# Selective-scan recurrence: five of sixteen states per sequence get their drive from ScalarE in transposed form, and GpSimd's share goes from six states to four

## The edit

Sequences 0 and 1 keep the six GpSimd states. From sequence 2 on, GpSimd drives four states (1, 4, 7, 11), and five (2, 5, 8, 13, 15) are "flipped": TensorE turns dt*u and B of the sequence once so that time lies on the partitions, ScalarE makes the drive as eight 128x128 products with a column of the turned B as the scale, and TensorE turns the eight blocks back into pb, where the scan reads them with no product on VectorE. The turned dt*u takes one of the two bb buffers, so GpSimd's drives have one bb left, and its loads are issued one unit later; the drives lie in ex and rl, which the softplus uses too. The store of the mixed output to xm2 moves from state 15 to state 0 of the next sequence, its TensorE part one state later. The bookkeeping of the semaphore counts is left out below.

```diff
-        POOLED = (1, 4, 7, 9, 12, 14)
-        NP = len(POOLED)
+        FIRST_FLIP = 2
+        POOLED = [(1, 4, 7, 9, 12, 14)] * FIRST_FLIP + [(1, 4, 7, 11)] * (NSEQ - FIRST_FLIP)
+        FLIPPED = [()] * FIRST_FLIP + [(2, 5, 8, 13, 15)] * (NSEQ - FIRST_FLIP)
...
-        bb = [sb(f"bb_{i}", [DI, L]) for i in range(2 if NP else 0)]
-        dbu = [sb(f"dbu_{i}", [DI, L]) for i in range(NDB if NP else 0)]
+        bb = [sb(f"bb_{i}", [DI, L]) for i in range(2)]
+        dbu = [sb(f"dbu_{i}", [DI, L]) for i in range(NDB)]
...
+        dtu_t, drive_t = bb[1], [ex, rl]
+        b_t = [sb(f"b_t{i}", [128, 128]) for i in range(2)]
...
+        def pe_flip_b(pe, s):
+            pe.wait_ge(px_free[1], freed(s, 1) + 1)
+            pe.wait_ge(bcf_done, 2 * s + 2)
+            for j in range(L // 128):
+                last = nc.tensor.transpose(px[1][:, NS * j:NS * j + NS], bcf[0:NS, j * 128:j * 128 + 128], cst[0:NS, IDN:IDN + NS])
+            last.then_inc(px_full[1], 1)
+
...
+        def pe_flip_dtu(pe, s, h):
+            pe.wait_ge(px_free[h], freed(s, h) + 2 + h)
+            pe.wait_ge(dtu_done, 2 * s + h + 1)
+            for j in range(0, HALF, 128):
+                last = nc.tensor.transpose(px[h][:, j:j + 128], dtu[s % 2][:, h * HALF + j:h * HALF + j + 128], ident)
+            last.then_inc(px_full[h], 1)
...
             atleast(pe, scan_done, u - 1)
+            if flipped(u):
+                t = flip_count(u)
+                pe.wait_ge(flip_drive, t + 1)
+                for j in range(0, L, 128):
+                    last = nc.tensor.transpose(pb[u % 2][:, j:j + 128], drive_t[t % 2][:, j:j + 128], ident)
+                last.then_inc(b_full, 1)
+                return
             for h in range(2):
                 last = nc.tensor.matmul(pb[u % 2][:, half(h)], w["sel"][:, n, :], bc3[q % 2][:, half(h)], start=True, stop=True)
             last.then_inc(b_full, 1)
...
                         if n == 7:
+                            if h and q + 1 >= FIRST_FLIP:
+                                pe_flip_b(pe, q + 1)
+                            else:
+                                pe_dt(pe, q + 1, h)
+                        if n == 8 and h and q + 1 >= FIRST_FLIP:
                             pe_dt(pe, q + 1, h)
+                        if n == 13 and q + 1 >= FIRST_FLIP:
+                            pe_flip_dtu(pe, q + 1, h)
                         if n == 9 + h:
                             pe_dt_add(pe, q + 1, h)
                     if n == 1:
                         pe_gate(pe, q, h)
                     if q % 2 == 0 and q > 0:
-                        if n == 13 and h == 0:
+                        if n == 14 and h == 0:
                             pe_out_early(pe, q // 2 - 1)
-                        if n == 14 and h == 0:
+                        if n == 15 and h == 0:
                             pe_out_late(pe, q // 2 - 1)
                     if n == 5 and h == 0:
                         pe_skip(pe, q)
-                if u == NS + 13:
+                if u == NS + 14:
...
+            if s > FIRST_FLIP:
+                used = max(n for n in FLIPPED[s - 1] if n < 9)
+                act.wait_ge(b_full, own_count(NS * (s - 1) + used) + 1)
...
+        def act_flip_b(act, s):
+            act.wait_ge(px_full[1], full(s, BT, 1))
+            atleast(act, flip_drive, flip_count(NS * (s - 1)))
+            nc.scalar.activation(b_t[s % 2][:, :], px[1][:, 0:128], ACT.Copy).then_inc(flip_in, 1)
+            act.wait_ge(flip_in, 3 * (s - FIRST_FLIP) + 1)
+            act.sem_inc(px_free[1], 1)
+
+        def act_flip_dtu(act, s, h):
+            act.wait_ge(px_full[h], full(s, FLIP, h))
+            atleast(act, flip_drive, flip_count(NS * s))
+            nc.scalar.activation(dtu_t[:, half(h)], px[h][:, :], ACT.Copy).then_inc(flip_in, 1)
+            act.wait_ge(flip_in, 3 * (s - FIRST_FLIP) + h + 2)
+            act.sem_inc(px_free[h], 1)
+
+        def act_flip_drive(act, u):
+            if u >= UNITS or not flipped(u):
+                return
+            q, n = divmod(u, NS)
+            t = flip_count(u)
+            if t >= 2:
+                behind = next(v for v in range(u - 1, -1, -1) if flipped(v) and flip_count(v) == t - 2)
+                act.wait_ge(b_full, own_count(behind) + 1)
+            if n > 10 and q < LAST:
+                for h in range(2):
+                    act.wait_ge(px_full[h], full(q + 1, ADD, h))
+            for j in range(L // 128):
+                last = nc.scalar.activation(drive_t[t % 2][:, j * 128:j * 128 + 128], dtu_t[:, j * 128:j * 128 + 128], ACT.Identity,
+                                            scale=b_t[q % 2][:, NS * j + n:NS * j + n + 1])
+            last.then_inc(flip_drive, 1)
...
-                    if q % 2 == 0 and q > 0 and n == 15:
-                        act_out(act, q // 2 - 1, h)
+                    if q % 2 and q > 1 and n == 0:
+                        act_out(act, (q - 1) // 2 - 1, h)
+                if n == 7 and FIRST_FLIP <= q + 1 < NSEQ:
+                    act_flip_b(act, q + 1)
+                act_flip_drive(act, u + 2)
+                if n == 13 and FIRST_FLIP <= q + 1 < NSEQ:
+                    for h in range(2):
+                        act_flip_dtu(act, q + 1, h)
...
+            if c < 2 and call == IN:
+                act.wait_ge(scan_done, NS * LAST)
...
                 dve.wait_ge(b_full, k + 1)
-                nc.vector.tensor_tensor(pb[u % 2][:, :], pb[u % 2][:, :], dtu[q % 2][:, :], ALU.mult).then_inc(dbu_done, 1)
-                dve.wait_ge(dbu_done, k + 1)
+                if not flipped(u):
+                    nc.vector.tensor_tensor(pb[u % 2][:, :], pb[u % 2][:, :], dtu[q % 2][:, :], ALU.mult).then_inc(dbu_done, 1)
+                    dve.wait_ge(dbu_done, product_count(u) + 1)
...
-            pool.wait_ge(bb_in[k % 2], 16 * (k // 2 + 1))
+            pool.wait_ge(bb_in, 16 * (k + 1))
             pool.wait_ge(dtu_done, 2 * q + 2)
             if k >= NDB:
                 v = next(v for v in range(u - 1, -1, -1) if pooled(v) and pool_count(v) == k - NDB)
                 pool.wait_ge(scan_done, v + 1)
-            nc.gpsimd.tensor_tensor(dbu[k % NDB][:, :], bb[k % 2][:, :], dtu[q % 2][:, :], ALU.mult).then_inc(pooled_done, 1)
+            nc.gpsimd.tensor_tensor(dbu[k % NDB][:, :], bb[0][:, :], dtu[q % 2][:, :], ALU.mult).then_inc(pooled_done, 1)
...
-            atleast(sp, pooled_done, k - 1)
-            sp.dma_start(bb[k % 2][:, :], scr[q % 2, n:n + 1, :].broadcast_to((128, L))).then_inc(bb_in[k % 2], 16)
+            atleast(sp, pooled_done, k)
+            sp.dma_start(bb[0][:, :], scr[q % 2, n:n + 1, :].broadcast_to((128, L))).then_inc(bb_in, 16)
...
-            for u in range(3):
+            for u in range(2):
...
-                sp_b(sp, u + 3)
+                sp_b(sp, u + 2)
```

More of the change, by code:

```diff
@@ L447, in build_all @@
         c_in = [sem(f"c_in{i}") for i in range(NCC)]
-        bb_in = [sem(f"bb_in{i}") for i in range(2)]
+        bb_in = sem("bb_in")
+        flip_in, flip_drive = sem("flip_in"), sem("flip_drive")
         ident, xs = w["cst"][:, IDN:IDN + 128], w["xs"]
+        dtu_t, drive_t = bb[1], [ex, rl]
+        b_t = [sb(f"b_t{i}", [128, 128]) for i in range(2)]
         ones = w["sel"][0:1, 0, :]
@@ L458, in pooled, with flipped, flip_count, product_count @@
         def pooled(u):
-            return u % NS in POOLED
+            return u % NS in POOLED[u // NS]
+        def flipped(u):
+            return u % NS in FLIPPED[u // NS]
         def pool_count(u):
-            return NP * (u // NS) + sum(1 for n in POOLED if n < u % NS)
+            return sum(1 for v in range(u) if pooled(v))
+        def flip_count(u):
+            return sum(1 for v in range(u) if flipped(v))
+        def product_count(u):
+            return own_count(u) - flip_count(u)
         def own_count(u):
@@ L468, in outs_before, with pieces, full, full_gate @@
             return max(0, (q - 1) // 2)
-        X, GATE, BC, BHI, BMID, DT, ADD = range(1, 8)
-        def full(s, piece):
+        X, GATE, BC, BHI, BMID, BT, DT, ADD, FLIP = range(9)
+        def pieces(s, h):
             if s == 0:
-                return {X: 1, DT: 2, ADD: 3}[piece]
-            return 3 + 7 * (s - 1) + outs_before(s - 1) + piece
+                return [X, DT, ADD]
+            if s < FIRST_FLIP:
+                return [X, GATE, BC, BHI, BMID, DT, ADD]
+            return [X, GATE, BC, BHI, BMID] + ([BT] if h else []) + [DT, ADD, FLIP]
+        def full(s, piece, h):
+            order = pieces(s, h) if s < NSEQ else [X, GATE]
+            return sum(len(pieces(v, h)) for v in range(s)) + outs_before(s - 1) + order.index(piece) + 1
         def bc_at(s, h):
             return px[h][:, :] if s else pb[1][:, h * HALF:(h + 1) * HALF]
[L481 to L491, removed]
+        def full_gate(q, h):
+            return full(q + 1, GATE if q < LAST else X, h)
+        def full_out(b, h):
```

(57 more changed lines are left out.)

## The computation

```python
u = jax.nn.silu((xc + conv_b[:, None]).transpose(0, 2, 1))
x_dbl = u @ W_x.T
dt = jax.nn.softplus(x_dbl[..., :dt_rank] @ W_dt.T + b_dt)
Bs = x_dbl[..., dt_rank:dt_rank + D_STATE]        # 16 states
Cs = x_dbl[..., dt_rank + D_STATE:]
A = -jnp.exp(A_log)

def step(h, inp):                                  # over 1024 time steps
    dt_t, B_t, C_t, u_t = inp
    dA = jnp.exp(dt_t[..., None] * A)
    h = dA * h + (dt_t * u_t)[..., None] * B_t[:, None, :]
    return (h, jnp.einsum('bdn,bn->bd', h, C_t))
```

## The kernel as it stood

| | before |
|---|---|
| time, median of 3 (lowest to highest) | 717.32 us (717.18 to 717.47) |
| the profiled execution's own time | 718.52 us |
| its span | 716.7 us |
| busy TensorE matmul | 614.1 us (86%) |
| busy VectorE | 584.4 us (82%) |
| busy ScalarE | 415.6 us (58%) |
| busy GpSimd | 451.3 us (63%) |
| granted TensorE clock, mean | 0.965 |

### One profiled run, no edit

How to read it: one execution, slowest core, us unless ns; L and a number is a source line. 1 busy time by engine, 2 the same in 40 slices (tenths; PEclk the granted TensorE clock), 3 DMA queues, 4 the chain that set the end, 5 groups by cost and what they waited for, 6 DMA issues and landing times.

```text
span 716.7 us, 10857 instructions
## 1 busy us (share of the span) xinstructions
PE 614.1 (86%) x3688; PEld 264.5 (37%) x3717; DVE 584.4 (82%) x622; ACT 415.6 (58%) x643; POOL 451.3 (63%) x240
## 2 busy tenths in 40 slices
PE   7889869779877978987888787988888979999996
PEld 3322213212222222222222213456655336777761
DVE  5799999999999999999999998455554548777754
ACT  4878677668567666864775752444545424444531
POOL 7599999999999999999999998600001200000002
PEclk9989999999999999999999999999999999999999
DMA  3776678686666666666676661000000000000001
GB/s 103 222 259 210 227 256 276 222 269 240 222 236 216 233 216 232 219 228 226 247 246 221 238 211 62 1 1 1 2 12 2 1 19 1 1 3 1 2 1 63
DMA packets 32106, 101.18 MB, mean 141 GB/s; under 512 B 6821, under 2 KB 7342, under 8 KB 32046
## 3 DMA queue, kind: packets, MB, share of 16 engines
q1 hardware_dynamic: 30806, 99.48, 41.0%
q10 hardware_dynamic: 920, 0.81, 0.4%
q0 software_dynamic: 320, 0.13, 0.1%
HBM read 94.64 MB, written 2.10 MB: 135 GB/s over the span
## 4 chain that ended last, share of the span: by engine, by line
PE 40%; DVE 23%; issue 19%; ACT 11%; POOL 2%; DMA 1%; DVEq 1%; SPq 0%; ACTq 0%; POOLq 0%
DVE hh_all L1589 10%; DVE pb L1584 8%; PE py L235 7%; PE pb L198 6%; PE px L258 5%; PE py L771 4%; POOL hc L1896 2%; ACT da L1281 2%; PE pb L1001 2%; PE px L800 2%; PE pb L759 2%; DVE dtu_all L1563 1%; ACT px L1220 1%; PE px L718 1%; PE px L248 1%
## 5 line engine op out<-in xcount | busy, mean ns | idle before, releaser
L1896 POOL TENSOR_TENSOR hc<-hh_all,cc 128x1024 f32<-128x1024 f32 x128 | 299.0, 2360 | 6.1 <-DVE hh_all L1589 4.6
L1589 DVE TENSOR_TENSOR_SCAN hh_all<-da,pb 128x1024 f32<-128x1024 f32 x80 | 182.9, 2287 | 5.0 <-ACT da L1281 2.0
L1910 POOL TENSOR_TENSOR yg<-w_xs 128x512 f32<-128x512 f32 x10 | 12.6, 1266 | 232.9 <-DVE w_xs L1723 141.4
L771 PE MATMUL py<-hc,w_cst 64*64 64x512 f32 x1024 | 150.2, 648 | 9.8 <-DVE yg L1600 9.6
L1907 POOL TENSOR_TENSOR dbu<-bb,dtu_all 128x1024 f32<-128x1024 f32 x48 | 113.4, 2362 | 4.7 <-DMA bb<-scr 4.7
L1589 DVE TENSOR_TENSOR_SCAN hh_all<-pb,dbu 128x1024 f32<-128x1024 f32 x48 | 108.9, 2269 | 1.7 <-DVE dtu_all L1563 1.7
L1584 DVE TENSOR_TENSOR pb<-pb,dtu_all 128x1024 f32<-128x1024 f32 x80 | 97.1, 1214 | 2.6 <-DVE dtu_all L1563 0.7
L759 PE MATMUL pb<-bc,w_sel 128*128 128x512 bf16 x137 | 47.1, 415 | 57.3 <-DVE hh_all L1589 55.3
L1281 ACT ACTIVATE pb<-dt_all,w_aneg 128x1024 f32<-128x1024 f32 x48 | 53.6, 1116 | 66.1 <-DVE hh_all L1589 65.7
L1281 ACT ACTIVATE da<-dt_all,w_aneg 128x1024 f32<-128x1024 f32 x80 | 89.8, 1138 | 2.7 <-DVE dt_all L1570 1.8
L771 PEld LDWEIGHTS py<-hc,w_cst 64*64 64x64 f32 x1024 | 31.7, 138 | 82.2 <-issue 49.4
(11 more groups left out here) (312 smaller groups left out, 1000.7 us busy)
## 6 DMA issues: line engine op xcount, KB each, us to landing
cc<-scr SPq DMA_DIRECT2D x128, 512.0 KB, 4.3
bb<-scr SPq DMA_DIRECT2D x48, 512.0 KB, 5.0
w_xs<-w_xm SPq DMA_DIRECT2D x8, 256.0 KB, 5.9
w_xs<-hc SPq DMA_DIRECT2D x6, 256.0 KB, 3.8
scr<-bcf SPq DMA_DIRECT2D x8, 128.0 KB, 4.5
out<-yg SPq DMA_DIRECT2D x4, 256.0 KB, 2.3
w_xst<-in_x SPq DMA_DIRECT2D x1, 512.0 KB, 4.3
w_cst<-in_consts ACTq DMA_DIRECT2D x1, 404.0 KB, 5.4
```

The source lines that it names most:

```text
L771: last = nc.tensor.matmul(py[part(t), half(r)], ident[part(r), part(r)], hc[u % NHC][part(r), half(t)], start=(n == 0), stop=(n == NS - 1) ...
L1589: nc.vector.tensor_tensor_scan(hh[u % NHH][:, :], decay[:, :], drive[:, :], 0.0, ALU.mult, ALU.add).then_inc(scan_done, 1)
L1896: nc.gpsimd.tensor_tensor(hc[u % NHC][:, :], hh[u % NHH][:, :], cc[u % NCC][:, :], ALU.mult).then_inc(hc_done, 1)
```

## A guess before measuring

GpSimd, at 51.9 us a sequence, was taken to set the period, with VectorE bounding next. 717.3 - 13 (six sequences at 2.2 us less) + 1.3 = 705.6 us; predicted 705.5 us, range 692 to 718.

## Measured

Run time went up by 7.0%.

| | before | with the change |
|---|---|---|
| time, median (runs beside each other) | 719.27 us | 769.95 us |
| ratio, 95% interval | | 1.0704 (1.0667 to 1.074) |
| the profiled execution, its span | 718.52 us, 716.7 us | 776.17 us, 774.4 us |
| end of the last scan in the trace | 444.1 us | 501.8 us |
| from there to the end | 272.6 us | 272.6 us |

The kernel is 7% slower, and all of it lies in the recurrence: the part behind the last scan is as long as before.

What follows compares the result with a forecast made beforehand.

Steps and rivals of the forecast that it cites:

- relieved as forecast: Recurrence, six of eight sequences: two drives leave GpSimd, 4.7 us, leaving 47.2 us; three products leave VectorE, 3.65 us.
- The single bb buffer: Sequences 0 and 1, where drives stand two units apart: costs perhaps 1 to 2 us.
- ScalarE's block of 128 columns: ScalarE's drives: 0.2 to 0.25 us a 128x128 activation, forty a sequence, 8 to 10 us; ScalarE at about 45 us.
- a period of 49.7 us: Recurrence: neither TensorE nor ScalarE packs fully in a fixed order, so about 49.7 us a sequence, 2.2 us less.
- The strongest rival named in the forecast: Recurrence: TensorE and blocked ScalarE fall behind the scan, drives come late; period 53 us, about 725 us; slower 0.23.
- the forecast's slower side: Whole kernel slower, chance 0.23: TensorE, at 50 us of work before any wait, and ScalarE fall behind the scan.
- the expected gain: Recurrence: 2.2 us less a sequence, six times that is 13 us.

## Afterwards

### Why the prediction was wrong

**The main cause.** The change is slower because three of the five drives that ScalarE now makes in each sequence (eight 128x128 products each) stand too late in its fixed order. They are issued one state before TensorE turns them back, between steps of ScalarE for which TensorE waits as well. With the drives of states 2, 5 and 8 issued one state earlier and nothing else altered, the kernel took 725.9 us instead of 770.0: 44 of the 51 us came back, on the same work. Taking seven eighths of the drives' work away instead gave 729.3 us, no better than moving them.

**What was right.** GpSimd was the bound before, and it was relieved as forecast: from 51.9 us a sequence to 46.7 (47.2 forecast); VectorE came to 46.8 (47.5 to 48.5). A transpose takes 0.13 us (1.04 to 1.09 us for eight at full clock), as read from the attention's transposes at 0.14. The single bb buffer and the earlier turning did slow sequence 1, which has no flipped states itself: 55.3 us for 51.1, and 54.8 with no flipped states at all. That is 4 us where 1 to 2 were forecast, for the single buffer alone, in sequences 0 and 1 together. How the 4 us divide between buffer and turning was not separated; GpSimd there waited once for the load into the one buffer:

```profile
122.89 2.36 POOL L1999 TENSOR_TENSOR dbu<-bb,dtu_all 128x1024 f32<-128x1024 f32 x1 [2.17 <-DMA bb<-scr]
```

**A term that was mis-sized.** ScalarE's block of 128 columns was estimated at 0.2 to 0.25 us from activations of 512 and 1024 columns. It takes 0.305 us (36.6 us for 120), so a drive is 2.44 us and five are 12.2 us a sequence, not 8 to 10. The Trainium skill, "ScalarE: Activation LUTs", Rules for kernel authors, budgets about 0.3 us an instruction and 0.83 ns an element, 0.41 us for 128 as an estimate; the trace shows 0.39 us for one, and 0.305 from start to start. This was not what failed: with the drives moved, ScalarE carried 167 us of work in 184 us, and 44 us came back.

**The step that failed.** The forecast added up each engine's work (TensorE at 49 to 50 us by the busy count, VectorE next at 47.5 to 48.5) and made a period of 49.7 us of it, which leaves 1 to 2 us over VectorE's work for waits in the fixed orders. That allowance failed: it had no term for what stands behind a drive in ScalarE's order. In the change the engines were busy 46.8 (VectorE), 46.7 (GpSimd), 47.5 (ScalarE) and 52.9 us (TensorE) in sequences of 61 and 65 us, so every engine waited 9 to 18 us in each. Followed through the trace, the chain of waits has one piece of work behind another: state 2's drive, Exps, table load, Silu, gate, sum, y at state 0; rounding of B, state 8's drive, transposes, sum, dt, turned B, softplus from state 6 on. Each drive in it adds its full 2.44 us to the chain. The longest wait of ScalarE itself is the one for the turned B, which stands on TensorE behind state 8's blocks: 30.4 us in six times with the change, 9.2 with the drives moved. The strongest rival named in the forecast, a period of 53 us with 725 us in all, had the direction and part of the mechanism, drives that come late, but only about a sixth of the size (8 of 51 us). It laid the lateness to TensorE's load and to ScalarE blocked on the turned blocks; the trace shows no wait of ScalarE ahead of a drive for turned blocks.

**The amplifier.** TensorE's waits were dear twice. Behind a wait of 3.83 us for state 8's drive the granted clock was 0.50, 1.2 GHz, for the next seven microseconds, and eight transposes took 1.94 us and a sum 1.99, each 1.09 us where the clock was 1.00. With TensorE fed with matmuls of zeros in its two long waits the clock read 1.00 from 240 to 340 us, and the kernel took 757.8 us: about 12 of the 51 us. The Trainium skill, "TensorE: Matmul & The Clock Gate", Part 1, tabulates two states of TensorE's clock, 1.2 GHz as the default and behind idleness and 2.4 GHz when busy; the trace agrees, with 0.50 and 1.00 and values between only where a reading spans a change. The forecast had no term for this loss of clock. It is a consequence of the waits: with the drives moved the clock read 1.00 from 236 to 420 us without any filling.

**TensorE's load** was the fear behind the forecast's slower side. With seven eighths of the transposes left out the kernel still took 763.8 us, and with all of them in place and the drives moved it took 725.9 us, TensorE being busy 43.5 and 48.3 us in two sequences of 50.5 and 54 us. So its load was not the cause.

**Where the expected gain would have gone anyway.** With ScalarE's and TensorE's part of the drives both cut to one eighth the kernel took 725.2 us, still 1.2% slower than before, although GpSimd and VectorE had the relief. In the run with the drives moved, VectorE was idle for 7.3 us of a sequence of 54 us, and these are its three longest waits there:

```profile
279.76 2.29 DVE L1683 TENSOR_TENSOR_SCAN hh_all<-pb,dbu 128x1024 f32<-128x1024 f32 x1 [1.90 <-ACT pb L1364]
...
303.72 2.29 DVE L1683 TENSOR_TENSOR_SCAN hh_all<-da,pb 128x1024 f32<-128x1024 f32 x1 [3.03 <-PE pb L798]
307.25 1.29 DVE L1694 TENSOR_TENSOR yg<-py,gate_all 128x512 f32<-128x512 f32 x2 [1.24 <-PE py L814]
```

The Exp of state 11 comes late behind the softplus, state 2's blocks are turned late in the sequences that also store the mixed output, and y waits for the sum. In that sequence the relief became new waits at these three places. With the five states put back on VectorE and the rest kept the kernel took 748.8 us: beside two more products a sequence than before, 2.4 us, ScalarE waits 27.9 us in six times for the turned B ahead of the softplus in it (18.3 us with both parts cut to one eighth). So the parts beside the drives can cost time by themselves; how much each of them costs was not measured.

**What stays open.** Which of the three drives, 2, 5 or 8, costs most was not separated, nor was the rest taken apart by a run of its own: with the drives moved the last scan still ends 6.5 us later than before, where sequence 1 took 4.9 us more and sequences 2 to 6 together 3.1, and the first and last a little less. Nor was the turned B, for which ScalarE waits ahead of the softplus, moved alone.

### What to carry to other kernels

Where engines issue in fixed orders and wait on each other both ways, sums of busy time bound the period from below but do not forecast it. Follow the chain once around a period and ask of every added instruction what stands behind it in its engine's order. An instruction that another engine awaits soon should be issued as early as its inputs and its buffer allow; here one place in the order was worth 44 us. And a wait put on TensorE can cost more than its length: behind a wait of 3.83 us here the clock stood at half for seven microseconds.

### What was not expected of the hardware

ScalarE's 128x128 activations ran 0.305 us from start to start, against 0.59 us for four times the columns: eight small ones took 2.44 us where one of 1024 columns takes 1.14. TensorE's clock fell to 0.50 behind waits of 1.7 and 3.8 us and stayed there for 7 to 10 us while the engine was mostly busy.
